# A masked-softmax attention layer: empty rows through a tiny constant, the shift's diagonal in eight blocks, and TensorE's products apportioned to steps by another rule

**Profiler page.** How to read it: one execution, slowest core, us unless ns; L and a number is a source line. 1 busy time by engine, 2 the same in 40 slices (tenths; PEclk the granted TensorE clock), 3 DMA queues, 4 the chain that set the end, 5 groups by cost and what they waited for, 6 DMA issues and landing times.

```text
span 1147.9 us, 49251 instructions
## 1 busy us (share of the span) xinstructions
PE 988.1 (86%) x22888; PEld 492.9 (43%) x22888; DVE 1026.9 (89%) x1503; ACT 1025.3 (89%) x989; POOL 128.8 (11%) x151
## 2 busy tenths in 40 slices
PE   3328989899999989989998999899898989989993
PEld 2113444444444445546444445444454444445441
DVE  7979988999999998999998999999989999999224
ACT  3469999999999999999989999999999999899992
POOL 3001101110111012101110112111011111110000
PEclk8659999999999999999999999999999999999997
DMA  9996788668786788678678778877697677873000
GB/s 217 223 188 103 130 147 141 113 121 148 136 166 116 142 140 162 112 144 142 116 154 149 127 125 158 151 120 133 122 184 129 117 130 140 158 123 65 3 21 10
DMA packets 77917, 150.01 MB, mean 131 GB/s; under 512 B 10960, under 2 KB 11024, under 8 KB 77584
## 3 DMA queue, kind: packets, MB, share of 16 engines
q0 software_dynamic: 65536, 134.23, 67.6%
q1 hardware_dynamic: 12176, 12.63, 3.6%
HBM read 278.94 MB, written 2.13 MB: 245 GB/s over the span
## 4 chain that ended last, share of the span: by engine, by line
PE 38%; DVE 23%; issue 16%; DMA 11%; ACT 10%; POOL 1%; SPq 0%; POOLq 0%; ACTq 0%; DVEq 0%
PE h_ps L802 18%; DVE junk L484 11%; DMA marks<-in_adj_dram 10%; PE den_ps L814 10%; PE act_ps L787 8%; ACT probs L385 7%; DVE dve_ps L562 4%; DVE marks L475 3%; PE dve_ps L787 2%; ACT act_ps L375 2%; DMA ent_sb<-n_L_gnn_entity_embs_dram 1%; PE dve_ps L834 0%; POOL marks L280 0%; DVE y_a L611 0%; DVE y_a L606 0%
## 5 line engine op out<-in xcount | busy, mean ns | idle before, releaser
L484 DVE CUSTOM_DVE_ANT_0 junk<-v_bcast,marks 128x2048 bf16<-128x2048 bf16 (+1 forms) x376 | 585.6, 1606 | 2.1
L802 PE MATMUL h_ps<-probs,ent_sb 128*32 128x512 f32 x4096 | 530.4, 594 | 4.2 <-issue 4.1
L385 ACT ACTIVATE probs<-act_ps,v2k_col 128x1024 f32<-128x1024 f32 x416 | 458.1, 1101 | 48.0 <-PE act_ps L787 47.4
L375 ACT ACTIVATE act_ps<-w_bcast,v_col 128x1024 f32<-128x1024 f32 x416 | 465.0, 1118 | 10.5
L787 PEld LDWEIGHTS act_ps<-shift_diag,marks 128*32 128x32 bf16 x13312 | 241.3, 97 | 318.4 <-issue 165.6
L787 PE MATMUL act_ps<-shift_diag,marks 128*32 128x128 bf16 x13312 | 286.3, 221 | 99.0 <-ACT act_ps L375 47.7
L814 PE MATMUL den_ps<-probs,ones_f 128*32 128x512 f32 x2048 | 281.9, 592 | 1.7 <-issue 1.4
L289 POOL DMA_DIRECT2D marks<-in_adj_dram x120 | 102.8, 861 | 894.8 <-PE act_ps L787 847.9
L802 PEld LDWEIGHTS h_ps<-probs,ent_sb 128*32 128x32 f32 x4096 | 130.8, 110 | 139.1 <-issue 117.0
L475 DVE TENSOR_SCALAR marks<-marks 128x2048 bf16<-128x2048 bf16 x240 | 157.3, 707 | 32.1 <-DMA marks<-in_adj_dram 32.0
L562 DVE TENSOR_SCALAR dve_ps<-w_bcast,nv_col,vk_col 128x1024 f32<-128x1024 f32 x96 | 129.0, 1344 | 24.7 <-ACT probs L388 23.0
(11 more groups left out here) (99 smaller groups left out, 265.6 us busy)
## 6 DMA issues: line engine op xcount, KB each, us to landing
marks<-in_adj_dram POOLq DMA_DIRECT2D x128, 1024.0 KB, 13.5
w_bcast<-w_kept_rows SPq DMA_DIRECT2D x8, 512.0 KB, 11.2
ent_sb<-n_L_gnn_entity_embs_dram SPq DMA_DIRECT2D x4, 512.0 KB, 6.9
probs<-in_x_dram SPq DMA_DIRECT2D x1, 2048.0 KB, 11.0
x_now<-in_x_dram SPq DMA_DIRECT2D x8, 256.0 KB, 9.2
out_dram<-y_b SPq DMA_DIRECT2D x8, 256.0 KB, 7.5
marks<-in_L_gnn_a_dram SPq DMA_DIRECT2D x2, 0.2 KB, 2.3
w_kept_rows<-w_rows SPq DMA_DIRECT2D x1, 32.0 KB, 6.0
```

Of the source, the lines that this page charges most:

```text
L375: nc.scalar.activation(act_ps[n % 2][:, :], w8_bcast[:, s % 2, :], ACT.Relu, bias=v8_col[:, j:j + 1]).then_inc(act_written, 1)
L385: nc.scalar.activation(probs[:, t % RING, :], act_ps[nth_of_act(u, t) % 2][:, :], ACT.Exp, bias=v2k_col[:, j:j + 1]).then_inc(exp_done, 1)
L484: nc.vector.tensor_tensor_reduce(out=junk[:, n % 2, 0:width], in0=v_bcast[:, first:first + width], in1=marks[slot(g)][:, b, at:at + width] ...
L802: mm = nc.tensor.matmul(h_ps[h * F + k * G:h * F + (k + 1) * G, :], ent_sb[:, j, k * G:(k + 1) * G], probs[:, t % RING, h * HB:(h + 1) * H ...
```

**Old kernel.**

| what | value |
|---|---|
| time, median of 3 runs | 1140.6 us (1137.87 to 1143.76) |
| profiled execution | 1149.66 us, span 1147.9 us, granted PE clock 0.969 of full |
| PE busy | 988.1 us (86%) |
| DVE busy | 1026.9 us (89%) |
| ACT busy | 1025.3 us (89%) |
| ACT exponential of an ACT tile (L385), mean | 1101 ns, 416 times |
| PE's masks waiting for ACT's relu (L375) | 47.7 us in 98 times, at most 1.3 us |
| DVE's score tiles waiting for ACT's exponential (L388) | 23.0 us in 5 times |
| stretch 80 to 1062 us | the steady periods; ACT, DVE and PE are each busy over 90% of it |

**Reference program.**

```python
Wh = item_embs @ W
We = entity_embs @ W
scores = (Wh @ a1)[:, None] + (We @ a2)[None, :]
e = jnp.where(scores > 0, scores, ALPHA * scores)
e = jnp.where(adj > 0, e, NEG_BIG)
attention = jax.nn.softmax(e, axis=1)
h_prime = attention @ entity_embs + item_embs
x = layernorm(x + elu(h_prime))
```

**Modification.** Three parts. First, the denominators' columns of PSUM are set to `TINY` instead of 0, `mean_ent` is scaled by `TINY` once, and a new product of one row adds `mean_ent` to all sums ahead of the transposes; the flag of empty rows and the two passes that used it go from the epilogue, which has 19 steps instead of 23. Second, `shift_diag` is made by eight `tensor_scalar` on 128 x 128 blocks instead of one `tensor_tensor` on 128 x 1024. Third, `pieces_by` weighs a step by `room(t)`: 2 for a tile of ACT, 1 for a tile of DVE, less 0.4 for each mask PE does in the step, less 0.5 in steps 5 to 8; before, every step weighed 2 but steps 5 to 8, which weighed 32/33. The last period's rule `last_pieces_by` is the same.

```diff
+    TINY = 2.0 ** -90
+    def room(t):
+
+        turns = (t + 1 == UT or by_act(t + 1)) + (t + 2 < UT and not by_act(t + 2))
+        return (2 if by_act(t) else 1) - 0.4 * turns - 0.5 * (t in TURN_AT)
+
     def pieces_by(step):
 
         last = UT + 2
-        loads = [UT / (UT + 1) if m in TURN_AT else 2.0 for m in range(HOLD, last)]
+        loads = [room(m % UT) for m in range(HOLD, last)]
         done = sum(loads[0:max(0, step - HOLD)]) / sum(loads)
         return int(PV * done + 0.5) if step < last else PV
...
-        NEPI, EPI_W, EPI_Y, EPI_LOW, EPI_X, EPI_VAR = 23, 7, 8, 14, 16, 22
+        NEPI, EPI_W, EPI_Y, EPI_LOW, EPI_X, EPI_VAR = 19, 5, 6, 10, 12, 18
...
-                nc.vector.tensor_copy(e_keep[:, u % (2 * H), :, 0], e_round[:, :, 0]).then_inc(guard_step, 1)
-                nc.vector.tensor_tensor(shift_diag[:, u % 2, :, :],
-                                        ident_b[:, :].rearrange("p (o n) -> p o n", o=1).broadcast_to([P, NB, P]),
-                                        e_round[:, :, :].broadcast_to([P, NB, P]), ALU.mult).then_inc(shift_ready, 1)
+                chained(nc.vector.tensor_copy(e_keep[:, u % (2 * H), :, 0], e_round[:, :, 0]), guard_step, n + 7)
+                for b in range(NB):
+                    ins = nc.vector.tensor_scalar(shift_diag[:, u % 2, b, :], ident_b[:, :], e_keep[:, u % (2 * H), b, :],
+                                                  None, ALU.mult)
+                ins.then_inc(shift_ready, 1)
...
-                nc.vector.memset(dve_ps[:, HB:HB + NB], 0.0).then_inc(cleared, 1)
+                nc.vector.memset(dve_ps[:, HB:HB + NB], TINY).then_inc(cleared, 1)
...
-                chained(nc.vector.tensor_scalar(e_flag[:, :, :], e_a[:, :, :], 0.0, None, ALU.is_equal), epi_step, n + 4)
-                chained(nc.vector.tensor_tensor(e_b[:, :, :], e_a[:, :, :], e_flag[:, :, :], ALU.add), epi_step, n + 5)
-                chained(nc.vector.reciprocal(e_a[:, :, :], e_b[:, :, :]), epi_step, n + 6)
+                chained(nc.vector.reciprocal(e_b[:, :, :], e_a[:, :, :]), epi_step, n + 4)
...
-                chained(nc.vector.tensor_tensor(y_b[:, :, :], mean_ent[:, :, :].broadcast_to([P, NB, F]),
-                                                rows_of(e_flag[:, :, :]), ALU.mult), epi_step, n + 11)
-                chained(nc.vector.tensor_tensor(y_a[:, :, :], y_a[:, :, :], y_b[:, :, :], ALU.add), epi_step, n + 12)
...
+                    nc.vector.tensor_scalar(mean_ent[:, 0, :], mean_ent[:, 0, :], TINY, None, ALU.mult).then_inc(pro_dve, 1)
...
+                    nc.tensor.matmul(dve_ps[:, 0:HB], ones_f[0:1, :], mean_ent[0:1, :, :].broadcast_to([1, NB, F]),
+                                     start=True, stop=True, skip_group_check=True)
                 nc.tensor.matmul(dve_ps[:, b * P:(b + 1) * P], hsum[:, b * P:(b + 1) * P], ident_f[:, :],
-                                 start=(b == 0), stop=True, skip_group_check=True)
+                                 start=False, stop=True, skip_group_check=True)
```

More of the change, by code:

```diff
@@ L146, in gat_resnorm_kernel @@
         e_b = sb("e_b", [P, NB, 1], fp32)
-        e_flag = sb("e_flag", [P, NB, 1], fp32)
         e_rstd = sb("e_rstd", [P, NB, 1], fp32)
@@ L589, in join @@
                 chained(nc.vector.tensor_tensor(e_a[:, :, 0], wd[:, 0, :], wd[:, 1, :], ALU.add), epi_step, n + 3)
-                chained(nc.vector.tensor_scalar(e_flag[:, :, :], e_a[:, :, :], 0.0, None, ALU.is_equal), epi_step, n + 4)
-                chained(nc.vector.tensor_tensor(e_b[:, :, :], e_a[:, :, :], e_flag[:, :, :], ALU.add), epi_step, n + 5)
-                chained(nc.vector.reciprocal(e_a[:, :, :], e_b[:, :, :]), epi_step, n + 6)
+                chained(nc.vector.reciprocal(e_b[:, :, :], e_a[:, :, :]), epi_step, n + 4)
                 chained(nc.vector.tensor_tensor(wr[:, :, :, 0], weight[:, :, :],
-                                                e_a[:, :, :].rearrange("p b o -> p o b").broadcast_to([P, H, NB]), ALU.mult),
-                        epi_step, n + 7)
+                                                e_b[:, :, :].rearrange("p b o -> p o b").broadcast_to([P, H, NB]), ALU.mult),
+                        epi_step, n + 5)
                 nc.vector.tensor_tensor(halves(y_a[:, :, :]), turned_h, halves(rows_of(wr[:, 1, :, :])), ALU.mult)\
@@ L604, in add_first @@
                 chained(nc.vector.tensor_tensor(h_first[:, :, :], h_first[:, :, :], rows_of(wr[:, 0, :, :]), ALU.mult),
-                        epi_step, n + 9)
-                chained(nc.vector.tensor_tensor(y_a[:, :, :], y_a[:, :, :], h_first[:, :, :], ALU.add), epi_step, n + 10)
-                chained(nc.vector.tensor_tensor(y_b[:, :, :], mean_ent[:, :, :].broadcast_to([P, NB, F]),
-                                                rows_of(e_flag[:, :, :]), ALU.mult), epi_step, n + 11)
-                chained(nc.vector.tensor_tensor(y_a[:, :, :], y_a[:, :, :], y_b[:, :, :], ALU.add), epi_step, n + 12)
+                        epi_step, n + 7)
+                chained(nc.vector.tensor_tensor(y_a[:, :, :], y_a[:, :, :], h_first[:, :, :], ALU.add), epi_step, n + 8)
                 dve.wait_ge(x_loaded, 16 * (s + 1))
-                chained(nc.vector.tensor_tensor(y_a[:, :, :], y_a[:, :, :], x_now[:, :, :], ALU.add), epi_step, n + 13)
+                chained(nc.vector.tensor_tensor(y_a[:, :, :], y_a[:, :, :], x_now[:, :, :], ALU.add), epi_step, n + 9)
                 nc.vector.tensor_scalar(y_b[:, :, :], y_a[:, :, :], 0.0, None, ALU.min).then_inc(epi_step, 1)
@@ L618, in elu_and_mean @@
                 chained(nc.vector.scalar_tensor_tensor(out=y_c[:, :, :], in0=y_a[:, :, :], scalar=0.0, in1=y_c[:, :, :],
-                                                       op0=ALU.max, op1=ALU.add), epi_step, n + 15)
+                                                       op0=ALU.max, op1=ALU.add), epi_step, n + 11)
                 chained(nc.vector.scalar_tensor_tensor(out=y_a[:, :, :], in0=y_c[:, :, :], scalar=-1.0, in1=x_now[:, :, :],
-                                                       op0=ALU.add, op1=ALU.add), epi_step, n + 16)
-                chained(nc.vector.tensor_reduce(e_a[:, :, 0], y_a[:, :, :], AX.X, ALU.add), epi_step, n + 17)
-                chained(nc.vector.tensor_scalar(e_b[:, :, :], e_a[:, :, :], -1.0 / F, None, ALU.mult), epi_step, n + 18)
+                                                       op0=ALU.add, op1=ALU.add), epi_step, n + 12)
+                chained(nc.vector.tensor_reduce(e_a[:, :, 0], y_a[:, :, :], AX.X, ALU.add), epi_step, n + 13)
+                chained(nc.vector.tensor_scalar(e_b[:, :, :], e_a[:, :, :], -1.0 / F, None, ALU.mult), epi_step, n + 14)
                 nc.vector.tensor_tensor(y_a[:, :, :], y_a[:, :, :], rows_of(e_b[:, :, :]), ALU.add).then_inc(epi_step, 1)
@@ L628, in variance @@
                 n = s * NEPI
-                dve.wait_ge(epi_step, n + 19)
-                chained(nc.vector.tensor_tensor(y_b[:, :, :], y_a[:, :, :], y_a[:, :, :], ALU.mult), epi_step, n + 20)
-                chained(nc.vector.tensor_reduce(e_b[:, :, 0], y_b[:, :, :], AX.X, ALU.add), epi_step, n + 21)
+                dve.wait_ge(epi_step, n + 15)
+                chained(nc.vector.tensor_tensor(y_b[:, :, :], y_a[:, :, :], y_a[:, :, :], ALU.mult), epi_step, n + 16)
+                chained(nc.vector.tensor_reduce(e_b[:, :, 0], y_b[:, :, :], AX.X, ALU.add), epi_step, n + 17)
                 nc.vector.tensor_scalar(e_a[:, :, :], e_b[:, :, :], 1.0 / F, EPS, ALU.mult, ALU.add).then_inc(epi_step, 1)
@@ L795, in weighted @@
                 if t == 0:
-                    pe.wait_ge(pro_dve, PRO_DVE + 1)
+                    pe.wait_ge(pro_dve, PRO_DVE + 2)
                 if t == 0 and u:
```

**Estimate beforehand.** The prediction took ACT to set the pace of the steady periods, its largest wait being for PE's masks. Sum: 1140.6 - 19 (mask waits) - 1 (end) = about 1120 us, range 1107 to 1137.

**After the run.** Run time went up by 0.99%.

| kernel | median | range | ratio to before, 95% interval |
|---|---|---|---|
| before | 1140.41 us | 1137.87 to 1143.76 | |
| changed | 1152.38 us | 1148.22 to 1157.60 | 1.0099 [1.006, 1.0137] |

The change makes the kernel slower by 1%, 12 us. The profiled execution of the kernel before, 1149.66 us, lies above its timed runs, and that of the changed kernel, 1148.22 us, at the low end of its own. So the totals of these two traces can't be subtracted to find the 12 us; they are read for their pattern, and the ratios of the experiments carry the sizes.

The account below looks back on a forecast made before the run.

Parts of the forecast that it names:

- waits about 40 us in the steady periods for PE's masks: Steady periods: of ACT's 47.4 us wait for masks, 6.0 is the first mask after the prologue, about 40 spread over periods.
- the new rule would halve this wait: Steady periods: the new apportioning removes half of ACT's 40 us wait for masks, about 18 to 20 us.
- The budget of a step: PE's pieces and masks per step against ACT's time: about 2.2 us with relu and exponential, 1.0 in a DVE tile's step.
- The step that "cost PE 1.9 us against 1.0": Step of a DVE tile, old rule: pieces 1.43 plus mask 0.45 us on PE against ACT's 1.0; new rule 1.0 us.
- The rival named as the strongest: Pieces in the maskless step ahead of a DVE tile delay PE's next mask: 27 us lost, about 1148 us; slower 0.08.
- The end: Last block: 1.8 us of removed DVE passes lie on the end, less about 0.9 us for the new product.
- the new product: The added product on PE, priced like a piece: about 0.9 us at the end.
- DVE's steps: DVE loses two passes of 0.69 us and two small ones per block, about 14 us; only the last block's 1.8 count.
- The diagonal: Making the diagonal on DVE, 1.22 us before, may become 0.8 to 1.4 us; only the first lies on the path.

Follow-up runs that it names:

- the same early end: The changed kernel with one piece of step 32 done in step 31, so steps 32 and 33 hold 1 and 2 pieces: 1161.90 us, 1.0103 to the kernel before.

**Why the prediction was wrong.**

**The main cause of the measured outcome is the new apportioning of TensorE's products to the steps.** Alone it made the kernel slower, 1.0076 [1.0043, 1.0110]; with the old apportioning put back into the changed kernel the time was that of the kernel before, 1.0004 [0.9970, 1.0039]. It was forecast to be the gain of the change.

A piece is here one weighted sum or denominator on PE, 0.86 us; a mask is the 32 small products on PE that ACT's exponential of a tile waits for, about 0.45 us. Tiles 14, 18, 22, 26 and 30 each follow a tile whose scores DVE writes, a step in which ACT has only 1.0 us of work.

- **That ACT sets the pace and waits about 40 us in the steady periods for PE's masks** was read rightly; that the new rule would halve this wait was the step that failed. ACT's wait for masks was 47.4 us before, 46.9 us with the new rule alone and 43.7 us in the changed kernel, and its wait at the copy of the sums rose from 7.0 to 16.1 us. With the new rule alone ACT's idle time moved from mask to mask: ahead of tiles 26 and 30 it fell from 22.0 to 8.4 us, ahead of tiles 14, 18 and 22 it rose from 13.3 to 29.0 us.
- **The budget of a step was worked out in fractions of a piece** (1.66 old; 1.13 per unit of weight new), PE's step against ACT's step. But PE does whole pieces of 0.86 us, and what counts is not whether a step fits but when the next mask starts. The rule gives the step of tile 13, which ACT finishes in 1.0 us, no piece, and by that puts a fourth piece ahead of the mask of tile 14; so also ahead of tile 22. One piece moved ahead of each of these two masks, with the old rule otherwise, made the kernel slower by 0.44% (1.0044 [1.0011, 1.0077]); ACT's idle time ahead of the two exponentials went from 3.0 and 1.2 to 8.3 and 11.5 us, and in the changed kernel it was 10.8 and 6.7 us. The step that "cost PE 1.9 us against 1.0" was no fault of the old rule: the mask of the next tile is done first in that step, so its pieces fall behind the mask and not in front of it.
- **The end of the period was not looked at**; its wait was put at nothing. ACT copies the sums in step 2 of the next period and waits there for the last piece. The new rule puts 4 pieces instead of 3 into the two steps before it, and ACT waits 0.51 us or more in every period. One piece moved there, with the old rule otherwise, made the kernel slower by 0.45% (1.0045 [1.0011, 1.0080]). With both places put back to the old count, and the rest of the new rule kept, the kernel took 0.9993 [0.9966, 1.0020] of the time before. So within the apportioning these two account for the 0.76%, by their middle values about half each. In the whole change the same early end gave 1.0103 [1.0063, 1.0142], no gain over the whole change's 1.0099; how the loss divides there stays open.
- **The rival named as the strongest had the right kind of mechanism**: pieces in the step without masks, just ahead of a DVE tile, make the next mask late. That was so at tiles 14 and 22. Its sizes were not right: it set 27 us of new waits against 20 us of old ones gone, and the trace of the new rule alone has 15.7 us more at three tiles and 13.6 us less at two; and it did not have the copy. So it is partly luck that its 1148 us lies near the measured 1152.38. Its chance, under a tenth, was too small.
- **The smaller terms.** The end: from the copy of the last sums to the last variance it took 14.2 us before (1128.57 to 1142.80) and 13.4 us after (1127.85 to 1141.27), 0.8 us saved, 0.9 forecast; the new product took 1.05 us where 0.9 was assumed. DVE's steps: with the mean's part alone DVE was busy 1014.9 us against 1026.9, 12 us less of the 14 forecast; that part alone gave 0.9981 [0.9958, 1.0004], so these 12 us hardly show in the time, as forecast. The diagonal: 1.39 us from first to last in eight passes against 1.22 us in one, near the upper bound of the 0.8 to 1.4 us forecast. Alone it cost 0.60% [0.33%, 0.86%], 6.8 us, more than 16 times the 0.2 us that it is longer; beside the mean's part the loss isn't seen. Why stays open.

The Trainium skill, "VectorE: DVE Perf Modes", section "The TRN2 errata", says that a VectorE instruction from SBUF pays a fixed extra cost whatever its size. The trace of the changed kernel is in line with it: a `tensor_scalar` in bf16 had a median of 248 ns over 128 columns and 685 ns over 2048, so a sixteenth of the columns took over a third of the time. The eight passes of the diagonal overlap, but they were no gain over the one.

**What to carry to other kernels.**

Where engines run in order and one waits for pieces of work of another, count whole instructions between the event that allows a piece and the event that needs it, and not the average load of a step: one 0.86 us product moved ahead of each of two masks cost 0.44%, and one put off by a step, right ahead of the copy of the sums, 0.45%, though PE did the same products. Before a schedule is spread "by room", list the deadlines that follow the work (the next mask, the copy) and let the filler come behind them. Time each part alone and together: of three parts here one changed nothing that shows, one cost 0.60% alone and nothing that shows beside the first, and the third made the loss.

**What the runs showed of the hardware that was not expected.**

- A product with one row of weights and 512 fp32 columns took 1.05 us in the chain, more than a piece with 0.86 us, which is four products with 128 rows and 32 columns of weights each; a single row was no cheaper.
- PE stands still within a group of 32 mask products, or between two, with nothing that the trace shows to wait for ("issue"): 14.6 us in 20 times, at most 2.5 us, in the kernel before; the longest is nearly three pieces of 0.86 us. The line is from PE's waits in the kernel before:

```profile
PE act_ps L787 <- issue: 14.6, 20, 2.5
```

- The same kernel had a median of 1139.76 us on one chip and 1149.98 us on another, 0.9%, nearly as much as the whole effect of the change; only runs on one chip could be compared.
